# Merging the first normalisation into the attention's prologue and first group, and a last group without work for a next one

## The diff under test

The phase of the first norm is gone. The attention's prologue loads the rows in four parts, and the norm's statistics are taken in three sections (rows of tiles 0 to 3, 4 to 7, 8 to 15). Tiles 0 to 3 are transposed and split right into the buffer from which the projections read; tiles 4 to 15 are split into staging slots (parts of buffers not yet in use) and stored to DRAM. Tiles 8 to 15 are transposed inside a first group with orders of its own. The first three weight units are loaded into three buffers, and VectorE, not GpSimd, makes their low parts. The zero output of the prologue is gone. The last group has orders of its own without the four units and the score tile of a next group, and it computes its own last output. Two semaphore offsets and the waits follow.

```diff
-        phase_first_norm(nc, x, resid, ps, ident, ident_bf, causal, xT_dram)
-        phase_attention(nc, resid, ps, ident, ident_bf, causal, xT_dram, wq, wk, wv, wo, cos, sin,
+        phase_attention(nc, x, resid, ps, ident, ident_bf, causal, xT_dram, wq, wk, wv, wo, cos, sin,
                         w1, w2, w3, dq1, dq2, dq3)
...
+        norm = RowNorm(ctx, nc, "n1", [(0, PER), (PER, 2 * PER), (2 * PER, NT)],
...
+        w_first = [w_raw[:, :, :].rearrange("p (a b) n -> p a b n", a=2)] + \
+            [probs_odd[:, 2 * i:2 * i + 2, 0:D].rearrange("p a (b n) -> p a b n", b=2) for i in range(2)]
...
+        SLOTS = (0, 1, 2, 0, 1, 2, 0, 1, 3, 4, 2, 0)
...
@@ sync: the prologue
+                load_rows(0, 0, PER)
                 load_w(0, 0)
-                load_x(0, -1, 4)
-                sp.dma_start(cos_t[:, :], cosT).then_inc(tables_loaded, 16)
-                sp.dma_start(sin_t[:, :], sinT).then_inc(tables_loaded, 16)
+                load_tables(0, slice(0, QT))
+                load_first(1)
+                load_first(2)
+                load_rows(1, PER, 2 * PER)
+                load_rows(2, 2 * PER, 3 * PER)
+                load_rows(3, 3 * PER, NT)
+                load_wo(0, 0)
+                keep(0)
+                load_tables(1, slice(QT, T))
                 sp.wait_ge(w_ready, 1)
-                load_w(0, 1)
-                load_wo(0, 0)
-                load_x(0, -1, 5)
...
@@ tensor: new functions, the prologue, the start of the first group
+                def turn_x(t):
+                    pe.wait_ge(xn_ready, t + 1)
+                    for k in range(KD):
+                        mm = pe.transpose(ps[:, bank_x(t), k * P:(k + 1) * P], xn(t)[:, k * P:(k + 1) * P], ident[:, :])
+                    mm.then_inc(xT_full, 1)
+
+                def x_left(t):
+                    pe.wait_ge(x_lo_done, t + 1)
+
+                pe.wait_ge(consts_ready, 3)
+                for t in range(4):
+                    turn_x(t)
                 project(0, -1, 4, 0)
-                pe.wait_ge(unit_left, 1)
                 project(0, -1, 4, 1)
-                pe.wait_ge(unit_left, 2)
+                bank_left(0, -1, 4, 0)
                 project(0, -1, 4, 2)
+                x_left(3)
                 turn_v(0, -1, 4)
-                pe.wait_ge(unit_left, 3)
+                bank_left(0, -1, 4, 1)
                 project(0, -1, 5, 0)
...
+                def first_batch(kv, b):
+                    project(kv, b, 1, 1)
+                    x_left(7)
+                    turn_v(kv, b, 1)
+                    turn_probs(kv, b, 0, 0)
+                    score(kv, b, 1, 0)
+                    score(kv, b, 1, 1)
+                    weigh(kv, b, 0, 0)
+                    x_left(4)
+                    turn_x(8)
...
-                for kv in range(KV):
-                    for b in range(B):
-                        batch(kv, b)
-                y_left(KV, 0, -2)
-                output(KV, 0, -1)
+                def last_batch(kv, b):
...
@@ vector: the prologue
+                measure(0, 0, 4)
+                norm.variance(v, nc, 0)
+                norm.invert(v, nc, 0)
+                split_w(0)
+                for t in range(4):
+                    split_x(t)
+                split_w(1)
+                v.wait_ge(tables_loaded[0], 32)
+                turn_cos(0, -1, 4, 0)
+                measure(1, 4, 8)
+                split_w(2)
+                turn_cos(0, -1, 4, 1)
+                norm.variance(v, nc, 1)
+                norm.invert(v, nc, 1)
...
+                first_batch(0, 0)
+                for n in range(1, NG - 1):
+                    batch(n // B, n % B)
+                last_batch(KV - 1, B - 1)
```

More of the change, by code:

```diff
@@ L141, in scalar @@
[L141 to L234, removed]
-                    nc.scalar.copy(xT[:, t % 2, 0, :], ps[:, t % 2, :]).then_inc(hi_done, 1)
@@ L368, in load_x @@
                     tt = ((b + m // 4) % B) * TB + 2 * (m % 4)
+                    n = quarter_no(kv, b, m)
+                    if 2 <= n < 4:
+                        sp.wait_ge(kept[n - 2], 16)
+                    if 2 <= n < 8:
+                        for i in range(2):
+                            sp.wait_ge(x_stored[slot(2 * n + i)], 16 * staged_before(2 * n + i) + 16)
                     sp.dma_start(xq[:, m % 2, :, :, :].bitcast(F32), xT_dram[tt:tt + 2].rearrange("t p h d -> p t h d")) \
@@ L447, in _ @@
+                store_x(6)
+                store_x(7)
+                store_inverse(0, -1, 8)
+                load_scale_row(0, -1, 8)
+                load_x(0, -1, 6)
+                keep(1)
                 sp.wait_ge(nf_zeroed, 1)
@@ L578, in _ @@
-                pool.wait_ge(tables_loaded, 32)
+                nc.gpsimd.memset(ident[:, :], 0.0).then_inc(zeroed, 1)
+                nc.gpsimd.memset(ident_bf[:, :], 0.0).then_inc(zeroed, 1)
+                nc.gpsimd.memset(causal[:, :], 0.0).then_inc(zeroed, 1)
+                pool.wait_ge(zeroed, 3)
+                for tile in (ident, ident_bf):
+                    nc.gpsimd.affine_select(out=tile[:, :], in_=tile[:, :], compare_op=ALU.not_equal, fill=1.0,
+                                            base=0, pattern=[[-1, P]], channel_multiplier=1).then_inc(consts_ready, 1)
@@ L752, in _ @@
                 project(0, -1, 5, 0)
-                for r in range(REP):
-                    if r == 2:
-                        pe.wait_ge(v_ready, 1)
-                    score(0, -1, 8, r)
-                pe.wait_ge(wo_zeroed, 2)
+                x_left(1)
+                turn_x(4)
+                turn_x(5)
+                x_left(2)
+                score(0, -1, 8, 0)
+                score(0, -1, 8, 1)
+                turn_x(6)
+                v_left(0, -1, 4)
+                turn_x(7)
@@ new lines, in _, with first_batch @@
+                score(0, -1, 8, 2)
+                score(0, -1, 8, 3)
+                def first_batch(kv, b):
+                    project(kv, b, 1, 1)
[7 more added lines that the diff above has]
+                    turn_x(8)
+                    bank_left(kv, b, 1, 1)
+                    project(kv, b, 1, 2)
+                    score(kv, b, 1, 2)
+                    score(kv, b, 1, 3)
+                    v_left(kv, b, 1)
+                    turn_x(9)
+                    score(kv, b, 2, 0)
+                    turn_probs(kv, b, 1, 0)
+                    turn_probs(kv, b, 1, 1)
+                    score(kv, b, 2, 1)
+                    x_left(9)
+                    turn_x(10)
+                    bank_left(kv, b, 1, 2)
+                    project(kv, b, 2, 0)
+                    weigh(kv, b, 1, 0)
+                    weigh(kv, b, 1, 1)
+                    x_left(10)
+                    turn_x(11)
+                    score(kv, b, 2, 2)
+                    score(kv, b, 2, 3)
+                    bank_left(kv, b, 2, 0)
+                    project(kv, b, 2, 1)
+                    x_left(11)
+                    turn_x(12)
+                    score(kv, b, 3, 0)
+                    turn_probs(kv, b, 2, 0)
+                    turn_probs(kv, b, 2, 1)
+                    score(kv, b, 3, 1)
+                    x_left(12)
+                    turn_x(13)
+                    x_left(8)
+                    output(kv, b, 0)
+                    score(kv, b, 3, 2)
+                    x_left(13)
+                    turn_x(14)
+                    bank_left(kv, b, 2, 1)
+                    project(kv, b, 2, 2)
+                    weigh(kv, b, 2, 0)
+                    turn_probs(kv, b, 2, 2)
+                    score(kv, b, 3, 3)
+                    x_left(14)
+                    turn_x(15)
+                    y_left(kv, b, 0)
+                    output(kv, b, 1)
+                    weigh(kv, b, 2, 1)
+                    weigh(kv, b, 2, 2)
+                    bank_left(kv, b, 2, 2)
+                    turn_v(kv, b, 2)
+                    turn_probs(kv, b, 3, 0)
+                    turn_probs(kv, b, 3, 1)
+                    y_left(kv, b, 1)
+                    score(kv, b, 4, 0)
+                    x_left(15)
+                    score(kv, b, 4, 1)
+                    weigh(kv, b, 3, 0)
+                    turn_probs(kv, b, 3, 2)
+                    ring_left(kv, b, 3, 3)
+                    turn_probs(kv, b, 3, 3)
+                    weigh(kv, b, 3, 1)
+                    v_left(kv, b, 2)
+                    output(kv, b, 2)
+                    weigh(kv, b, 3, 2)
+                    score(kv, b, 4, 2)
+                    weigh(kv, b, 3, 3)
+                    y_left(kv, b, 2)
+                    project(kv, b, 3, 0)
+                    score(kv, b, 4, 3)
+                    score(kv, b, 5, 0)
+                    bank_left(kv, b, 3, 0)
+                    output(kv, b, 3)
+                    score(kv, b, 5, 1)
+                    turn_probs(kv, b, 4, 0)
+                    turn_probs(kv, b, 4, 1)
+                    y_left(kv, b, 3)
```

(277 more changed lines are left out.)

1112 lines of the change are left out of this document (940 added, 172 removed).

## What the kernel has to compute

```python
def _layernorm(x, axis=-1, eps=1e-05):
    m = jnp.mean(x, axis=axis, keepdims=True)
    v = jnp.var(x, axis=axis, keepdims=True)
    return (x - m) / jnp.sqrt(v + eps)
...
    def _L0_attn_ref(x, wq, wk, wv, wo):
...
        q = q * cos + _rotate_half(q) * sin
        k = k * cos + _rotate_half(k) * sin
...
        scores = jnp.einsum('bhtd,bhsd->bhts', q, k) * (1.0 / np.sqrt(HD))
...
        att = jax.nn.softmax(scores, axis=-1)
        out = jnp.einsum('bhts,bhsd->bhtd', att, v)
        out = out.transpose(0, 2, 1, 3).reshape(B, T, H * HD)
        return out @ wo
...
    x = x + _L0_attn_ref(_layernorm(x, axis=-1), L0_attn_wq, L0_attn_wk, L0_attn_wv, L0_attn_wo)
    x = x + _L0_ffn_ref(_layernorm(x, axis=-1), L0_ffn_w1, L0_ffn_w2, L0_ffn_w3)
    x = x + _L1_attn_ref(_layernorm(x, axis=-1), L1_attn_weight, L1_attn_mask)
    x = x + _L1_ffn_ref(_layernorm(x, axis=-1), L1_ffn_A, L1_ffn_B, L1_ffn_Wr)
    return x
```

## Baseline

| | before |
|---|---|
| median of 3 runs | 2905.41 us (2902.58 to 2906.77) |
| profiled execution | 2905.42 us, span 2903.6 us |
| TensorE busy | 2773.4 us (96%) |
| VectorE busy | 2013.3 us (69%) |
| ScalarE busy | 1596.4 us (55%) |
| GpSimd busy | 1092.5 us (38%) |

### One profiled run, no edit

How to read it: one execution, slowest core, us unless ns; L and a number is a source line. 1 busy time by engine, 2 the same in 40 slices (tenths; PEclk the granted TensorE clock), 3 DMA queues, 4 the chain that set the end, 5 groups by cost and what they waited for, 6 DMA issues and landing times. The chain is left out here.

```text
span 2903.6 us, 44902 instructions
## 1 busy us (share of the span) xinstructions
PE 2773.4 (96%) x16552; PEld 2402.6 (83%) x16552; DVE 2013.3 (69%) x3203; ACT 1596.4 (55%) x3243; POOL 1092.5 (38%) x878
## 2 busy tenths in 40 slices
PE   3799999999999999999999999999996999998999
PEld 2688888888888888888888888888885788886998
DVE  4377777778777777878777777777776454557544
ACT  2466666666666666666766666666664211116221
POOL 0535544554545455445535544454541000003000
PEclk9899999999999999999999999999998999999999
DMA  6212222232222223123212312232224000002000
GB/s 234 70 53 71 65 65 75 47 99 48 86 69 64 57 67 97 48 75 82 63 53 71 80 50 75 70 90 56 67 67 119 22 22 22 22 11 58 15 23 22
DMA packets 119414, 185.19 MB, mean 64 GB/s; under 512 B 26352, under 2 KB 69488, under 8 KB 119088
## 3 DMA queue, kind: packets, MB, share of 16 engines
q1 hardware_dynamic: 119216, 182.56, 22.7%
HBM read 160.10 MB, written 22.42 MB: 63 GB/s over the span
## 5 line engine op out<-in xcount | busy, mean ns | idle before, releaser
L1003 ACT CAST a_pT_hi<-ps 128x512 fp32r<-128x512 f32 x576 | 331.2, 587 | 330.4 <-PE ps L705 282.8
L666 PE MATMUL ps<-a_xq,a_w_hi 128*128 128x256 f32 x1568 | 450.5, 287 | 30.7 <-DMA a_xq<-xT_scratch 14.6
L667 PE MATMUL ps<-a_xq,a_w_hi 128*128 128x256 f32 x1568 | 447.5, 285 | 0.0
L668 PE MATMUL ps<-a_xq,a_w_lo 128*128 128x256 f32 x1568 | 447.4, 285 | 0.0
L1198 DVE TENSOR_REDUCE a_nmax<-ps 128x1 f32<-128x128 f32 (+7 forms) x516 | 385.0, 749 | 86.2 <-PE ps L698 79.7
L518 POOL TENSOR_TENSOR a_swapped<-a_swapped,a_sin 128x512 f32<-128x512 f32 (+1 forms) x196 | 224.6, 1146 | 557.5 <-ACT a_swapped L973 442.1
L1208 DVE TENSOR_TENSOR a_pT_lo<-ps,a_pT_hi 128x512 fp32r<-128x512 f32 x576 | 384.5, 685 | 66.1 <-ACT a_pT_hi L1003 64.3
L666 PEld LDWEIGHTS ps<-a_xq,a_w_hi 128*128 128x128 f32 x1568 | 304.0, 194 | 39.2 <-DMA a_xq<-xT_scratch 15.0
L667 PEld LDWEIGHTS ps<-a_xq,a_w_hi 128*128 128x128 f32 x1568 | 304.2, 194 | 5.1
L668 PEld LDWEIGHTS ps<-a_xq,a_w_lo 128*128 128x128 f32 x1568 | 304.4, 194 | 0.0
L697 PE MATMUL ps<-a_kT_lo,a_qT_hi 128*128 128x512 f32 (+5 forms) x772 | 302.2, 391 | 0.0
(11 more groups left out here) (203 smaller groups left out, 6627.3 us busy)
## 6 DMA issues: line engine op xcount, KB each, us to landing
a_xq<-xT_scratch SPq DMA_DIRECT2D x67, 1024.0 KB, 7.0
a_scale_row<-inv_scratch SPq DMA_DIRECT2D x129, 256.0 KB, 4.5
q_raw<-in_L_ffn_w_dram SPq DMA_DIRECT2D x51, 192.0 KB, 6.8
a_w_raw<-in_L_attn_wq_dram SPq DMA_DIRECT2D x18, 512.0 KB
dq_scratch<-q_deq SPq DMA_DIRECT2D x96, 96.0 KB, 3.7
xT_scratch<-n_xT SPq DMA_DIRECT2D x16, 512.0 KB, 2.6
a_wo_raw<-in_L_attn_wo_dram SPq DMA_DIRECT2D x9, 512.0 KB, 7.0
a_w_raw<-in_L_attn_wo_dram SPq DMA_DIRECT2D x9, 512.0 KB, 6.0
```

Source lines behind the costliest of these rows:

```text
L666: pe.matmul(out, w_hi[:, u, k, cols], x_hi, start=k == 0, stop=False)
L667: pe.matmul(out, w_hi[:, u, k, cols], x_lo, start=False, stop=False)
L668: mm = pe.matmul(out, w_lo[:, u, k, cols], x_hi, start=False, stop=k == KD - 1)
L1003: nc.scalar.copy(pT_hi[:, ring_slot(t, j), :], ps[:, ring_bank(t, j), :]).then_inc(ring_hi_done, 1)
```

## On the chip

Run time went down by 1.3%.

The changed kernel takes 2868.64 us (median of 4 runs, 2867.08 to 2869.92) against 2906.09 us before (4 runs): 37.5 us less, a ratio of 0.9873 with a 95% interval of 0.9856 to 0.989. The prediction was 2858 us, with a range of 2834 to 2882 us. The profiled execution took 2867.08 us, with a span of 2865.3 us.

The account below looks back on a forecast made before the run. Waits and low clock were taken to bound the start, TensorE the last group, then VectorE and the chain of tiles. 2905 - 26 (start) - 18 (end) = 2861 us; 2858 us expected with freed loads, range 2834 to 2882 us.

Parts of the forecast that it names:

- The start: Prologue: first projection at 26 us instead of 67, first group near 72 us instead of about 107, 35 us earlier.
- the price of a projection unit: Prologue: four units of 24 matmuls at 284 ns cost 27 us, perhaps 45 us with low clock and hand-overs.
- The give-back in the first group: First group: eight tiles' transposes, 9 us, and some 5 us of waits go back; the dropped all-zero output returns about 5 us.
- the transposes: First group: eight tiles' transposes on TensorE, 32 x 272 ns, cost 9 us.
- the dropped zero output: Dropping the all-zero output gives back about 5 us.
- the term of waits: First group: waits on staging slots and on a fuller VectorE cost some 5 us.
- The end: Last group: four units, 27 us, and a short score tile, about 4 us, leave TensorE; 18 of 31 us gained.
- the chain through VectorE and ScalarE: Last group: VectorE, with about 37 us of work in the last 50 us, and the chain of tiles become the limit.
- The net of the start: Earlier first group less what that group gives back, plus the dropped all-zero output: about 26 us gained.
- freed loads: Dropped loads also free the queue, so 2858 us is expected instead of the summed 2861 us.
- The way to a slower kernel: Prologue and whole first group at 0.67 clock: costs 65 us against 44 saved, 2926 us; slower by over 0.2%: chance 0.03.

## Review

### Why the prediction was right in its direction and range, and where its steps missed

**Main cause.** The kernel is 37.5 us faster because its first group of heads starts 58.0 us earlier on TensorE (50.3 instead of 108.4 us). Four normalised tiles, not sixteen, stand before the first projection, they don't go through DRAM, and the first weights have three buffers. By the two traces the first transposes start 7.8 us earlier (13.0 instead of 20.8 us), the way from there to the first projection is 39.4 us shorter (6.6 instead of 46.0 us), and the four projection units and the scores up to the first group are 10.8 us shorter (30.8 instead of 41.6 us). Before, TensorE waited 9.8 us there for ScalarE to read the first projection out; ScalarE's copies stood behind a cast that waited 7.9 us for the next weights to be loaded. No run took the three changes apart. Of the 58.0 us the first group gives 24.9 us back, mostly because it now also normalises, transposes, splits and stores eight tiles: with these left out the first group lasted 131.0 instead of 151.4 us, 21.4 of the 24.9 us came back, and the kernel took 2842.4 us. Trimming the last group added 3.4 us in the profile.

**The start was underestimated.** The prediction put the first projection at 26 us and the first group at 72 us, 35 us ahead; measured were 19.6 and 50.3 us, 58.0 us ahead. Of the 23 us that it missed, 6 lie before the first projection and 15 between it and the first group. The step that failed there is the price of a projection unit, 24 times the mean duration of 284 ns, 6.8 us, or 27 us for four, and 45 us with the low clock and the hand-overs. These durations overlap: in the last group of the kernel before, a matmul of 0.28 us is followed by the next after 0.12 us, and a unit takes 2.86 us from its first matmul to the next operation (2151.45 to 2154.31 us); even at the low clock it took 5.3 us (30.01 to 35.27 us in the changed kernel). The four units took 15.2 us in the changed prologue; the rest of the 30.8 us are waits, transposes and scores. The Trainium skill, "TensorE: Matmul & The Clock Gate", section "Part 2: What happens when you issue a matmul", says that the drain of one matmul overlaps the fill of the next, so that a stream costs its spacing and not its latency. The trace agrees: 24 starts in 2.86 us, 119 ns each, against a duration of 284 ns.

**The give-back in the first group was underestimated.** The prediction allowed 9 us for the transposes and 5 us for waits, less 5 us for the dropped zero output: 9 us net. It was 24.9 us counted from TensorE's start of the group, 19.4 us from VectorE's, which comes later. The transposes are cheap (eight of 128 columns in 1.03 us when TensorE doesn't wait), so that term was too high; the dropped output had taken 2.8 us (120.26 to 123.06 us), so that term was too high as well; the step that failed is the term of waits. Windows over the whole first group, before and after (TensorE's busy time is the second figure):

```profile
109.50:241.50 132.00, 131.11 (x828) 114.79 (x827) 101.03 (x147) 85.42 (x179) 59.45 (x49) 0.99 0.17 49
...
57.00:208.40 151.40, 134.05 (x813) 115.27 (x814) 105.05 (x161) 89.64 (x186) 59.50 (x49) 0.95 0.28 85
```

TensorE stood idle for 17.3 us of it, against 0.9 us before: 16.5 of the 19.4 us by which the group is longer. Leaving out the transposes shortened the first group by 3.9 us, leaving out the stores by 4.6 us, and taking away, besides the transposes, the waits between ScalarE and VectorE another 8.1 us. The group varied by 2.2 us among runs with the same orders (151.4 to 153.6 us), so the two small steps are small indeed. The largest part that was measured is thus that a tile's operations stand at fixed places in the written orders of two engines that wait for each other. Two rows of the changed kernel, VectorE's timeline in the first group, show it:

```profile
94.75 0.69 DVE L2147 TENSOR_TENSOR a_wo_raw<-ps,a_wo_raw 128x512 fp32r<-128x512 f32 x1 [5.52 <-ACT a_wo_raw L1550]
...
103.28 0.69 DVE L2147 TENSOR_TENSOR a_probs_even<-ps,a_probs_even 128x512 fp32r<-128x512 f32 x1 [3.53 <-ACT a_probs_even L1550]
```

VectorE stands still for 5.5 us before the first of these splits, because ScalarE's copy of the same tile comes behind an operation in ScalarE's order that waited 5.6 us for a matmul of TensorE's; TensorE in turn waits 2.4 us for this split. The granted clock was 0.95 over the group, against 0.99 before; its direct share is small, as TensorE was busy for only 2.9 us longer.

**The end was overestimated.** The prediction took 31 us of TensorE's work out of the last group and counted 18 us. There are about 14 us in it (four units of 2.9 us, the scores and a transpose), the same mis-sized price. And the kernel with the last group put back had a last group of 137.8 us, against 131.3 to 134.4 us in the five runs with the trimmed one, so 3.4 to 6.5 us of the 14 are gained. That the chain through VectorE and ScalarE would take over, the reason given, is borne out in direction: with only the 96 matmuls put back, the waits late in the group were filled and the last group took 135.6 us, at most 4.3 us more for 11.6 us of work. That VectorE would be the limit there isn't borne out: in the run without the late tiles, with the clock at 1.00, TensorE was busy for 5.95 of 10 us late in the trimmed group, VectorE for 7.41 and ScalarE for 5.94. No engine was full there; the time went into hand-overs between them.

**What held.** The direction, and the places where time comes and goes. The net of the start was forecast as 26 us and was 33.1 us; the end as 18 us and was 3.4 us; the time, 10.6 us above the forecast and inside the range, came out near because the misses partly cancel, which is luck. The 3 us put down to freed loads weren't seen: eleven of the fourteen groups between last about 129.8 us in both kernels, and nothing ties the three longer ones before to loads. The way to a slower kernel, a low clock through the whole first group, didn't come: the clock was 0.63 in 40 to 50 us and mostly 0.83 to 1.00 after that.

**Open.** About 5 us of the first group's 20 us are the late tiles' own operations, their slots or what they displace, and weren't separated. How much each of the three changes to the prologue brings wasn't separated either.

### What to carry to other kernels

Price a run of matmuls by the distance between their starts in the timeline, not by count times mean duration; here the second is 2.4 times the first. Work that is moved from a phase of its own into a full, hand-ordered stretch costs less by its busy time than by the places where one engine's fixed order must wait for another's; look for what stands behind each new wait. Work taken from the busiest engine only pays as far as the rest of the chain can close the gap: read whether that engine had been waiting there without it.

### What the runs showed of the hardware

TensorE's clock took back part of the gain of removed work in some runs: in the changed kernel's last group the clock fell to 0.57 in 2130 to 2140 us after TensorE had been busy for 7.93 of 10 us, and with the 96 matmuls put back it stayed at 1.00, so that six probability-times-value matmuls that took 2.6 us (2131.14 to 2133.76 us) took 1.65 us. The levels are 1.2 and 2.4 GHz, and a window's mean between them mixes both. The Trainium skill, "TensorE: Matmul & The Clock Gate", section "Part 1: The HAM clock gate (the "warmup" mystery)", says that the default state is throttled and that activity releases the throttle; these two runs agree with it. A third run shows that the gaps alone don't decide. The kernel without the late tiles has the same orders in its last group, and the counterpart of these windows reads:

```profile
2107.00:2117.00 10.00, 5.95 (x37) 4.50 (x36) 7.41 (x11) 5.94 (x11) 0.00 (x0) 1.00 0.00 1
```

Here the clock stayed at 1.00 over much the same waits (1.93 and 1.85 us, against 1.92 and 1.84 us), and the same six matmuls took 1.65 us. The trimmed last group took 132.1 us in this run, against 134.4 us in the changed kernel, so the fall of the clock can be worth some 2 us and doesn't come in every run. I hadn't expected that giving an engine less to do could slow what is left of its work.
